# Self attention's relative bias skewed from 16 copies of each row, and the first loads reordered and split

**Profile.** One profiled execution on the slowest core, in us unless ns is written; L12 is line 12 of the kernel. 1 busy time (PEld: TensorE's weight loads), 2 busy tenths in 40 slices (PEclk: granted clock), 3 DMA queues, 4 the chain that ended last, 5 costly groups with the idle time before them and its releaser, 6 DMA issues. The chain is left out here.

```text
span 1801.4 us, 44456 instructions
## 1 busy us (share of the span) xinstructions
PE 1604.9 (89%) x12684; PEld 1208.6 (67%) x12684; DVE 1017.8 (56%) x3550; ACT 891.5 (49%) x2785; POOL 670.5 (37%) x972
## 2 busy tenths in 40 slices
PE   3899999999999997779999889999999998988886
PEld 3677777777777685556666566666666666856664
DVE  1355555555555516766776455555555555566775
ACT  1454544444444433336666455555555554256664
POOL 0222222222222305545555345445544543034443
PEclk9899999999999999879999999999999999989998
DMA  7920003000000022000000334334333432000000
GB/s 183 180 60 0 0 10 133 10 9 9 9 9 9 31 82 67 1 12 21 21 17 24 96 112 126 102 92 120 104 103 94 131 91 62 2 19 19 18 13 22
DMA packets 72668, 99.97 MB, mean 55 GB/s; under 512 B 10264, under 2 KB 69502, under 8 KB 72062
## 3 DMA queue, kind: packets, MB, share of 16 engines
q1 hardware_dynamic: 72574, 98.78, 20.2%
HBM read 63.20 MB, written 35.56 MB: 55 GB/s over the span
## 5 line engine op out<-in xcount | busy, mean ns | idle before, releaser
L877 POOL TENSOR_SCALAR probs<-probs,rr 112x375 f32<-112x375 f32 (+1 forms) x384 | 201.6, 525 | 626.3 <-DVE rr L1533 626.3
L1148 ACT ACTIVATE probs<-biased,mx 112x375 f32<-112x375 f32 (+1 forms) x384 | 205.9, 536 | 437.7 <-DVE mx L1528 432.6
L1229 DVE COPY probs_T<-ps_turned 125x336 f32<-125x336 f32 (+1 forms) x384 | 163.2, 425 | 137.4 <-PE ps_turned L1961 132.9
L914 POOL TENSOR_SCALAR v<-v,rr 112x375 f32<-112x375 f32 x256 | 148.9, 600 | 211.9 <-DVE rr L1402 211.9
L1528 DVE CUSTOM_DVE_ANT_0 biased<-ps_four,w 112x375 f32<-112x375 f32 x256 | 138.9, 542 | 133.8 <-PE ps_four L1953 125.5
L1052 ACT ACTIVATE v<-w,mx 112x375 f32<-112x375 f32 x256 | 154.2, 607 | 97.3 <-DVE mx L1391 97.1
L840 POOL TENSOR_TENSOR bd_stage<-bd_stage,content_mask 112x486 f32<-112x486 f32 x128 | 167.7, 1329 | 85.6 <-DVE bd_stage L1332 85.6
L1961 PE MATMUL ps_turned<-ident,probs 112*125 112x112 f32 (+1 forms) x896 | 173.2, 287 | 12.8 <-ACT att_T L984 9.8
L1961 PEld LDWEIGHTS ps_turned<-ident,probs 112*125 112x125 f32 (+1 forms) x896 | 124.3, 183 | 53.1 <-issue 23.1
L1953 PE MATMUL ps_four<-kT,qz 64*112 64x375 f32 (+1 forms) x768 | 144.1, 453 | 12.5 <-DVE mx L1528 12.5
L1980 PE MATMUL ps_turned<-probs_T,v 125*64 125x112 f32 (+1 forms) x1792 | 129.3, 271 | 14.7 <-DVE probs_T L1229 13.9
(11 more groups left out here) (240 smaller groups left out, 3784.8 us busy)
## 6 DMA issues: line engine op xcount, KB each, us to landing
skew_xl<-bd_stage SPq DMA_DIRECT2D x128, 212.6 KB, 2.7
w<-skew_xl SPq DMA_DIRECT2D x128, 164.1 KB, 2.7
ctx_in<-in_ctx SPq DMA_DIRECT2D x32, 375.0 KB
skew_ca<-ff_out SPq DMA_DIRECT2D x1, 3402.0 KB, 38.1
w<-skew_ca SPq DMA_DIRECT2D x1, 2625.0 KB, 24.8
region_b<-in_L_xattn_sa_wkv SPq DMA_DIRECT2D x1, 2048.0 KB, 9.8
region_a<-in_L_xattn_ca_wkv SPq DMA_DIRECT2D x1, 2048.0 KB, 28.9
region_b<-in_L_xattn_ff_w SPq DMA_DIRECT2D x2, 1024.0 KB, 6.5
```

The lines of the kernel that those rows point to most:

```text
L877: nc.gpsimd.tensor_scalar(pb[0:S, k, 0:s.NK], pb[0:S, k, 0:s.NK], rr[0:S, k:k + 1], 1.0, ALU.mult, ALU.mult).then_inc(sems["normed"], 1)
L914: nc.gpsimd.tensor_scalar(pb8[0:S, k, :], pb8[0:S, k, :], rr8[0:S, k:k + 1], 1.0, ALU.mult, ALU.mult).then_inc(sems["normed"], 1)
L1148: nc.scalar.activation(pb[0:S, k, 0:s.NK], tb[0:S, i % 2, 0:s.NK], ACT.Exp, bias=mx[0:S, k:k + 1], scale=-1.0, accum_out=rs[0:S, k:k + 1]) ...
L1229: return nc.vector.tensor_copy(out, in_)
```

**Old kernel.**

| what | value |
|---|---|
| median of 3 runs | 1805.79 us (1796.17 to 1815.2) |
| the profiled execution, its time / its span | 1803.22 us / 1801.4 us |
| TensorE matmuls, busy | 1604.9 us (89%) |
| VectorE, ScalarE, GpSimd busy | 1017.8, 891.5, 670.5 us |
| granted TensorE clock, mean | 0.963 |
| HBM read, written | 63.20 MB, 35.56 MB |
| DMA, busy share in the first three of 40 slices | 7, 9, 2 tenths |
| skew_sa store, KB, issue to landing | 1561.0 KB, 19.4 us |
| skew_ca store, KB, issue to landing | 3402.0 KB, 38.1 us |

**Reference program.**

```python
def rel_pos_bias(emb, num_q, num_k):
    rel = k_pos[None, :] - q_pos[:, None]        # depends on k - q alone
    ...
    return jnp.transpose(emb[bucket], (2, 0, 1))[None]

def attention(x, ctx, ...):                      # x = attention(x, x) + x, then attention(x, ctx) + x
    q = layer_norm(x) @ wq; k, v = split(layer_norm(ctx) @ wkv)
    sim = (einsum('bhnd,bhmd->bhnm', q, k) + rel_pos_bias(rel_emb, n, m)) * SCALE
    out = einsum('bhnm,bhmd->bhnd', softmax(sim), v)
    return out @ wo + bo
```

**Modification.** The DRAM copies go from 112 to 16 per head (`QR`), for both attentions; the load back becomes seven loads of 16 queries each, from the same 16 copies with another offset. The first loads are put in another order and split: the relative rows of self attention first, then x of two batches, then the first 640 (`FIRST`) of the 1,024 columns of q, k and v, the bias, the other 384 columns, wo, and x of the other six batches. Waits are split to match. The product for cross attention's relative rows moves behind the first projections, into another PSUM bank, and a copy ahead of the first wait loads ScalarE's table; the parities of the head mask are computed at the dff stage.

```diff
+QR = 16
+FIRST = 5 * P
-        sk_sa = nc.dram_tensor("skew_sa", [H, S, US], F32, kind="Internal").ap()
-        sk_ca = nc.dram_tensor("skew_ca", [H, S, U], F32, kind="Internal").ap()
+        sk_sa = nc.dram_tensor("skew_sa", [H, QR, US], F32, kind="Internal").ap()
+        sk_ca = nc.dram_tensor("skew_ca", [H, QR, U], F32, kind="Internal").ap()
...
-        def by_query(dram, width, n):
-            return bass.AP(dram.tensor, S - 1, [[width - 1, S], [S * width, H], [1, n]])
+        def by_query(dram, width, n, a):
+            return bass.AP(dram.tensor, S - 1 - QR * a, [[width - 1, QR], [QR * width, H], [1, n]])
...
+            def batches(first, n, sem):
+                load(X[0:S, first * D:(first + n) * D]..., io["x"][first:first + n]..., sem)
+            def sa_weights(cols, sem):
+                wload(w["sa"][0][:, :, cols], io["L0_xattn_sa_wq"][:, cols], sem)
+                for part in range(2):
+                    moved = slice(part * F + cols.start, part * F + cols.stop)
+                    wload(w["sa"][1][:, :, moved], io["L0_xattn_sa_wkv"][:, moved], sem)
+            load(emb[0:32, 0:H], io["L0_xattn_sa_rel"], s_emb)
+            load(W[0:32, 0:US], io["hot_sa"], s_emb)
+            batches(0, 2, s_x0)
             load(ident[:, :], io["ident"], s_const)
             load(vec[:, :], io["vecs"], s_const)
-            load(hmask[:, :], io["hmask"], s_const)
-            load(caus[0:S, :], io["causal"], s_const)
-            load(X[0:S, 0:D], io["x"][0], s_x0)
-            load(emb[0:32, 0:H], io["L0_xattn_sa_rel"], s_emb)
-            load(emb[0:32, H:2 * H], io["L0_xattn_ca_rel"], s_emb)
-            load(W[0:32, 0:US], io["hot_sa"], s_emb)
-            load(W[0:32, US:US + U], io["hot_ca"], s_emb)
-            wload(w["sa"][0], io["L0_xattn_sa_wq"], s_wsa)
-            wload(w["sa"][1], io["L0_xattn_sa_wkv"], s_wsa)
+            sa_weights(slice(0, FIRST), s_wsa)
+            load(emb[0:32, H:2 * H], io["L0_xattn_ca_rel"], s_embc)
+            load(W[0:32, US:US + U], io["hot_ca"], s_embc)
+            sp.wait_ge(s_relc, 1)
+            load(sk_sa, tb[0:H, 0, 0:US].unsqueeze(1).to_broadcast([H, QR, US]), s_relo)
+            sp.wait_ge(s_relo, 16)
+            for a in range(S // QR):
+                load(bias_sa[a * QR:(a + 1) * QR, :, :], by_query(sk_sa, US, S, a), s_relsa)
+            sa_weights(slice(FIRST, F), s_wsb)
+            wload(w["sa"][2], io["L0_xattn_sa_wo"], s_wso)
+            batches(2, B - 2, s_x1)
+            row("sa", 0, "L0_xattn_sa_bo", 0)
+            load(hmask[:, :], io["hmask"], s_masks)
+            load(caus[0:S, :], io["causal"], s_masks)
             sp.wait_ge(s_relc, 2)
-            load(sk_sa, tb[0:H, 0, 0:US].unsqueeze(1).to_broadcast([H, S, US]), s_relo)
-            load(X[0:S, D:B * D]..., io["x"][1:B]..., s_x0)
-            sp.wait_ge(s_relo, 16)
-            load(bias_sa[0:S, :, :], by_query(sk_sa, US, S), s_relsa)
-            wload(w["sa"][2], io["L0_xattn_sa_wo"], s_wsa)
-            row("sa", 0, "L0_xattn_sa_bo", 0)
-            load(sk_ca, rel_ca.unsqueeze(1).to_broadcast([H, S, U]), s_relo)
+            load(sk_ca, rel_ca.unsqueeze(1).to_broadcast([H, QR, U]), s_relo)
             load(mcur[0:S, :], io["content"], s_skr)
             load(mu8[0:S, :], io["segment"], s_skr)
...
-            load(bias_w[0:S, :, :], by_query(sk_ca, U, J), s_relca)
+            for a in range(S // QR):
+                load(bias_w[a * QR:(a + 1) * QR, :, :], by_query(sk_ca, U, J, a), s_relca)
...
             act.wait_ge(s_zero, 3)
+            copy(pb[0:S, 0, 0:S], cmk[0:S, 0:S])
-            act.wait_ge(s_relp, 2)
+            act.wait_ge(s_relp, 1)
             copy(tb[0:H, 0, 0:US], psJ[0][0:H, 0:US], scale=0.125).then_inc(s_relc, 1)
-            copy(rel_ca, psJ[1][0:H, 0:U], scale=0.125).then_inc(s_relc, 1)
...
+                    if s.name == "sa" and isinstance(bb, int) and bb == 0:
+                        pe.wait_ge(*((s_wsa, 48) if t < FIRST // P else (s_wsb, 48)))
...
                     for job in s.early():
                         project(s, 0, job)
+                    if s.name == "sa":
+                        pe.wait_ge(s_embc, 32)
+                        pe.matmul(psO_bank[0:H, 0:U], emb[0:32, H:2 * H], W[0:32, US:US + U], start=True, stop=True).then_inc(s_relp, 1)
...
-                        pe.wait_ge(s_wsa, 48)
+                        pe.wait_ge(s_wso, 16)
+                        pe.wait_ge(s_relc, 2)
```

More of the change, by code:

```diff
@@ L393, in program @@
         s_cred = once("s_cred")
-        s_const, s_x0 = once("s_const"), once("s_x0")
+        s_const, s_x0, s_x1, s_masks = once("s_const"), once("s_x0"), once("s_x1"), once("s_masks")
+        s_wsb, s_wso, s_embc = once("s_wsb"), once("s_wso"), once("s_embc")
         s_hi = {n: once("s_hi_" + n) for n in ("ca", "xl")}
@@ L626, in _ @@
             sp.wait_ge(s_cred, 5)
+            def batches(first, n, sem):
+                load(X[0:S, first * D:(first + n) * D].rearrange("p (b d) -> p b d", b=n),
+                     io["x"][first:first + n].rearrange("b s d -> s b d"), sem)
+            def sa_weights(cols, sem):
[3 more added lines that the diff above has]
+                    wload(w["sa"][1][:, :, moved], io["L0_xattn_sa_wkv"][:, moved], sem)
@@ L635, in _ @@
-            load(W[0:32, 0:US], io["hot_sa"], s_emb)
-            load(W[0:32, US:US + U], io["hot_ca"], s_emb)
-            wload(w["sa"][0], io["L0_xattn_sa_wq"], s_wsa)
-            wload(w["sa"][1], io["L0_xattn_sa_wkv"], s_wsa)
-            sp.wait_ge(s_relc, 2)
-            load(sk_sa, tb[0:H, 0, 0:US].unsqueeze(1).to_broadcast([H, S, US]), s_relo)
-            load(X[0:S, D:B * D].rearrange("p (b d) -> p b d", b=B - 1), io["x"][1:B].rearrange("b s d -> s b d"), s_x0)
-            sp.wait_ge(s_relo, 16)
@@ L856, in first @@
                         power(s, 0)
-                    if s.name == "sa":
-                        pool.wait_ge(s_x0, 32)
                     for job in s.early():
@@ L878, in turn @@
                                                     ALU.mult, ALU.mult).then_inc(sems["normed"], 1)
+                    if not before and s.name == "sa":
+                        pool.wait_ge(s_x1, 16)
                 over_batches(pool, s, first, turn)
@@ L984, in copy @@
                 return nc.scalar.activation(out, in_, ACT.Identity, **kw)
-            act.wait_ge(s_const, 64)
             act.wait_ge(s_zero, 3)
-            act.wait_ge(s_relp, 2)
+            copy(pb[0:S, 0, 0:S], cmk[0:S, 0:S])
+            act.wait_ge(s_relp, 1)
             copy(tb[0:H, 0, 0:US], psJ[0][0:H, 0:US], scale=0.125).then_inc(s_relc, 1)
-            copy(rel_ca, psJ[1][0:H, 0:U], scale=0.125).then_inc(s_relc, 1)
+            act.wait_ge(s_const, 32)
             def evac(s, bb, job):
@@ L1142, in first @@
                             evac(s, 0, job)
+                    if s.name == "sa":
+                        act.wait_ge(s_relp, 2)
+                        copy(rel_ca, psO_bank[0:H, 0:U], scale=0.125).then_inc(s_relc, 1)
                 def exp(s, b, i):
@@ L1219, in _ @@
             sa, ca, dff, dsa, ded, xl, xff, rms = STAGES
-            dve.wait_ge(s_const, 64)
             dve.wait_ge(s_zero, 3)
[L1223 to L1226, removed]
             def copy(out, in_):
@@ L1368, in norm_first, with parities @@
                 mask_now(s, 0)
+            def parities():
+                dve.wait_ge(s_masks, 32)
+                for u in range(2):
+                    nc.vector.tensor_reduce(par[:, u:u + 1], hmask[:, :].rearrange("p (g u) -> p u g", u=2)[:, u:u + 1, :], AX.X,
+                                            ALU.add).then_inc(s_par, 1)
+                dve.wait_ge(s_par, 2)
             def attn16(s):
@@ L1510, in first @@
                             seg_add(s, 0, job[1])
-                    if s.name == "sa":
-                        dve.wait_ge(s_x0, 32)
                 def biased(s, b, i):
@@ L1520, in biased @@
                     if s.name == "sa" and i == 0:
-                        dve.wait_ge(s_relsa, 16)
+                        dve.wait_ge(s_relsa, 16 * (S // QR))
                     if s.name == "ca" and i == 0:
-                        dve.wait_ge(s_relca, 16)
+                        dve.wait_ge(s_relca, 16 * (S // QR))
                     if s.name == "xl":
@@ L1570, in turn @@
                             normed(*upcoming, i - FROM + 2)
+                    if not before and s.name == "sa":
+                        dve.wait_ge(s_x1, 16)
                 over_batches(dve, s, first, turn)
@@ L1658, in feed @@
                 if s.name == "dff":
+                    parities()
                     dve.wait_ge(s_row["dff"], 16)
@@ L1700, in _ @@
             pe.sem_inc(s_cred, 2)
[L1701 to L1707, removed]
+            pe.wait_ge(s_emb, 32)
+            pe.matmul(psJ[0][0:H, 0:US], emb[0:32, 0:H], W[0:32, 0:US], start=True, stop=True).then_inc(s_relp, 1)
+            pe.wait_ge(s_const, 32)
```

(6 more changed lines are left out.)

**Effect.** The edit saved 1.6% of the run time.

| | before | after |
|---|---|---|
| median | 1802.67 us (4 runs, 1796.17 to 1815.2) | 1776.2 us (4 runs, 1770.32 to 1777.7) |
| ratio after / before | | 0.9842, 95% interval 0.9803 to 0.9881 |
| span of the profiled execution | 1801.4 us | 1775.9 us |
| mean granted clock of that execution | 0.963 | 0.970 |
| last sum of self attention's batches 1 and 2 | 82.75, 109.14 us | 64.46, 88.53 us |

The account below looks back on a forecast made before the run. It took TensorE's path through self attention, starved three times in the first 80 us, as the bound; 13 us at the second scores, about 2 for clock and 6 at the second stop sum to 21 from 1805.79: 1784 us, range 1772 to 1795.

Parts of the forecast that it names:

- The way to the bias: Self attention's start: the store shrinks to about 230 KB, landing at 17 us, with the bias at 25.
- The second scores, 13 us earlier: Self attention, after the sixth head pair: scores go on at 30 us in place of 43.03, 13 us gained.
- The early start, counted as part of it: TensorE's first projections in self attention: they start near 15 us in place of 18.98.
- 2 us because the clock needn't fall after the first stop: TensorE after the 10.45 us wait for the bias: about 2 us more gained, as the clock needn't fall.
- The second stop: TensorE mid-product, ending at 78.91: late instructions cost 5.78 us plus about 4 of half clock; 60% saved, 6 us.
- The guess that a part would stay: Second stop: instructions may come late elsewhere, behind cross attention's weights, so only 60% is counted, 6 us.
- The sum and the time: Whole kernel: 21 us saved from 1805.79, none given back by later stages; 1784 us predicted, range 1772 to 1795.

**Why the prediction was right, but for three of its terms.**

**Main cause.** The gain comes from the fewer copies of the relative rows in DRAM, in two ways. With 16 copies alone, in the old order of loads, the kernel took 1774.98 us, as the whole change did (1776.2, from 1802.67); with the new order alone, 1800.96. Self attention's shorter store (223 KB in place of 1561) takes away TensorE's wait of 10.45 us for the bias. Cross attention's shorter store (486 KB in place of 3402) lets TensorE's instructions come in time, or less late: when all of cross attention's traffic (store, weights, load back) was held back in the kernel before, the stop of 5.78 us in mid-product was gone, with the half clock behind it, and the second batch ended 9.95 us earlier. With self attention's copies alone the kernel took 1790.6 us and still stood 2.1 and 4.4 us; cross attention's copies on top took both stops away and brought the second batch's end from 98.65 to 86.02 us.

**The way to the bias: right.** I put the end of the short store at 17 us and the bias at 25. The loads back were issued at 16.67, and VectorE's first addition, at 25.71, waited for a score and not for the bias.

**The second scores, 13 us earlier: right in size.** I forecast them at 30 us in place of 43.03, behind some 2 us of waiting for the second weight part. They came at 29.73, behind 2.66 us of that wait.

**The early start, counted as part of it: wrong.** I reckoned that projections would start near 15 in place of 18.98 and that this would help. The 18.98 was the transposes of x; the projections started at 21.04 before, and at 15.64 after. Of these 5.4 us, 2.4 were left at the second scores (29.73 us, against 32.13 with the copies alone and the old start) and none at the first batch's end (64.5 us, against 61.9). The split gave the lead back in the wait for the second weight part, a stop of 1.96 us and slow matmuls after both.

**2 us because the clock needn't fall after the first stop: wrong.** It fell after the wait of 2.66 us as well: the granted clock was 0.71 from 30 to 35 us, and the next four matmuls of a projection took 1.19 us together, as they had after the long stop. Transposes of the next batch, at 50.26 before and 36.47 after, show a lead of 13.8 us, so the term was 0.5 us. With the copies alone, where no wait stood in that place and the clock stayed at 1.00, the lead grew by 1.9 us over the same stretch, from 10.9 to 12.8: the size was right there, and behind the wait of 2.66 us, of which I had counted some 2 us myself, most of it was gone.

**The second stop: right in mechanism, and in the share saved by luck.** I read it as instructions that come late through busy DMA engines, put its price at 5.78 us and some 4 us of half clock, and counted 60% of that, 6 us. Holding cross attention's traffic back in the kernel before confirmed the reading, and the price: the lead of that run grew by 9.7 us across the stop, from 0.3 us at the projection ahead of it (60.10 for 60.37) to 9.95 us at the second batch's end. In the changed kernel the lead grew from 14.5 to 20.6 us across it: 6.1 us, of which 3.8 us is the shorter stop and the other 2.3 us come from the shorter fall of the clock. The guess that a part would stay was right for this order of loads, though the instructions came late at nearly the same place and not elsewhere; in the old order none of it stayed, and nothing in the rows had given the 60%. Another 0.7 us, which the forecast hadn't, came at a short stop of 0.42 us that the kernel before has at 59.89 us and the changed kernel hasn't.

**The sum and the time.** The forecast sum was 21 us; the trace has 20.6 us at the second batch's end and at the sixth's, so nothing was given back within that stage. The time came out 26.5 us lower by the medians, inside the range but 7.8 us below the 1784 us forecast. Some 3 us of these are the base: the forecast started from 1805.79 us, the median of three executions, and with a fourth it is 1802.67. What lies between beyond that is not settled. From there on the lead of the two profiled executions wanders: 21.5 us at the ends of cross attention's first and second batches, 24.7 us from its fourth to its seventh, 21.6 us at 1010.6 us of the kernel before, 25.5 us at the end. Where it moves in cross attention, single batches take 47.3 us in place of 45.7, in 50 us windows in which the granted clock is 0.97 and not 1.00. Single executions of one kernel differ likewise: with copies alone 1793.35 us (the one traced) at a mean granted clock of 0.960, and 1769.0 us at 0.976.

Three things stay open. The new order alone led by 8.8 us at the second batch's end in its one trace, and its ten executions show no gain. The clock's wandering in later stages was not tied to anything that the change does. And it wasn't tried why, with the same short stores, the instructions came in time in the old order and 1.96 us late in the new one; the rows show only that TensorE needed them near 59.4 us in the one and at 58.2 in the other, and that their packet moved after 55.5 and after 56.5 us.

**What to carry to other kernels.**

When an engine stands between two instructions of one product, with no releaser and the DMA engines full, look in the DMA records for the packet of instructions, and hold the bulk traffic back in one run: if the stop goes, the price of that traffic is more than its bytes. A load that isn't needed for 100 us can stop an engine now, so shrink it or issue it where no packet of instructions is due: the same traffic, started at 123.7 us, cost TensorE nothing. And with one queue in program order, an earlier start is worth only what the queue can feed after it: price the second part's landing before splitting a load.

**What the runs showed of the hardware that was not expected.**

A packet of instructions of 0.02 MB is moved early when the DMA engines are idle (before 60.5 us, for a need at 72.8) and late when a large store and loads fill them (after 76.5 us, for a need at 73.1). The engine stood 1.96 to 5.78 us for it in the kernels where it came late. Such packets are few (52 on that queue in the kernel before, 0.85 MB). Where none came, from 89 to 232 us of the run that held cross attention's traffic back, the same traffic kept the DMA engines 0.91 busy and TensorE didn't stand. Stops of TensorE as short as 2.66 and 1.96 us were each followed by a stretch at a lower granted clock, 0.71 and 0.66 on average over 5 us. Executions of the same kernel spread by 24 us (1769.0 to 1793.35), the longer ones at lower mean clock, which is as much as this change is worth: marks in the trace, early in the program, told parts of the change apart that the times could not.
